# Graph network on one core: indirect stores of messages given a bound on their goals

## The chip, the cores and the metric

The kernel runs on one core of a Trainium2 chip. The metric is the device time of that core in microseconds (us), from the start of the program to its end; lower is better.

## The reference

A graph of 12,500 nodes with 48 features and 212,500 edges goes through four layers, each followed by a sum with its input and a layer norm. All of them gather values of source nodes and add them up at destination nodes (or the other way round in layer 1):

```python
def _L0_gnn_ref(node_feat, edge_feat, src, dst, eps):
    m = jax.nn.relu(node_feat[src] + edge_feat)
    neigh = jax.ops.segment_sum(m, dst, num_segments=N_NODES)
    return (1.0 + eps[0]) * node_feat + neigh
# L1: twice  x = segment_sum(w[:, None] * x[c], r)          with w from the degrees
# L2: twice  segment_sum(x[src], dst) @ w_rel + x @ w_root + b
# L3: relu(segment_sum(adj_vals[:, None] * (x @ w)[src], dst) + b)
x = _layernorm(x + _L0_gnn_ref(x, edge_attr_48, src, dst, L0_gnn_eps), axis=-1)
x = _layernorm(x + _L1_gnn_ref(src, dst, x), axis=-1)
x = _layernorm(x + _L2_gnn_ref(x, edge_index, ...), axis=-1)
x = _layernorm(x + _L3_gnn_ref(x, L3_gnn_w, L3_gnn_b, src, dst, edge_weight), axis=-1)
```

So there are six passes over the edges: one "edge" pass (L0, with edge features), four "plain" passes (L1 and L2) and one "weight" pass (L3).

## The kernel before

The nodes are dealt out to 98 blocks of up to 128 (block = node number modulo 98, place in the block = the rest). The edges between one source block and one destination block form a cell. Each cell's edges are packed into **units** of K = 8 slots, and each block's units into **batches** of T = 128 units, one unit on each partition. The number of batches is fixed from the worst case: BATCHES = 370, so U = 370 x 128 = 47,360 units. Counting the reference's edge list by cell gives 30,702 units that hold an edge; every one of the 98 blocks has between 299 and 329 of them in three batches, in the order of the source blocks and in that of the destination blocks. So batches 0 to 293 hold them all (37,632 places, 6,930 of them empty, nearly all in the third batch of each block), and batches 294 to 369 (76 batches) hold none.

The program has three kinds of stages, one after the other:

- **Rank** (about 350 to 2,460 us of the trace): a place is found for each edge, and GpSimd scatters the edge's row to DRAM with 1,664 indirect transfers of 128 rows of 208 bytes (L483).
- **Store stage of each pass.** For each of the 370 batches: SyncE loads the part numbers, broadcast to 128 partitions (`part_row`, 640 KB for GB = 5 batches, two buffers, L401 and L408); VectorE compares them to make a selector (L1230 in plain passes, L1232 in the others); TensorE multiplies selector by node values (L938 or L944); ScalarE and VectorE turn the products into a message tile (`msg`, L692 in plain passes, or `z_row` in the edge pass); GpSimd issues one indirect transfer that writes the tile's 128 rows, each to the row of its unit in the other order (L507, 2,304 bytes a row; L515 in the edge pass, 1,548 bytes a row). The tiles are a ring of RING = 10: batch t + 10 may fill a tile only when the transfer of batch t has landed (`s_store`).
- **Sum stage of each pass.** When all stores have landed, SyncE loads the messages back batch by batch (L416, 288 KB each), VectorE makes one-hots (L1032), TensorE adds up (L966), VectorE reduces (L1296), and GpSimd adds to the block's sum (L532).

The goal of each unit's row is in `goal`. A unit without edges has a goal of U or more: in the source order the shift of a unit whose slots name nobody is U (`shift_rows[:, :, NB:NBX] = U`), in the other order the goal field was preset to U + a number of its own. Both DRAM tensors have 2U rows, the upper U of which no one reads; the rows below U that no unit is sent to hold zeros from a fill at the start. The edge pass in its store stage also loads the edge rows (1,040 KB for five batches, L386), the shifts (L388) and then the part numbers, in this order on SyncE, each after the forming (L1241) of earlier batches.

What the GpSimd program waits for before a store: in plain passes `s_staged[2]`, the last of ScalarE's three copies of that batch; in the weight pass `s_low` and `s_parted` (VectorE L1263 and ScalarE L743); in the edge pass `s_z` (L1241), `s_noted` (ScalarE L714) and once in five batches `s_found`.

Of the kernel before, what the change touches and what calls it, by code (L numbers as in the profile page):

```python
# [6 lines left out]
I32 = mybir.dt.int32  # L7
# [24 lines left out]
U = BATCHES * T  # L32
# [22 lines left out]
def rounds(engine, n, body):  # L55

    body(0)
    with engine.Fori(1, n) as i:
        body(i)


def wait_past(engine, semaphore, count):

    if not isinstance(count, int) or count > 0:
        engine.wait_ge(semaphore, count)


def load_blocks(engine, registers, numbers):

    engine.load(registers, numbers)  # L70
    return [engine.snap(r, min_val=0, max_val=NB - 1) for r in registers]


def gnn_program(nc, x_in, src_in, dst_in, ea_in, w_in, eps_in, w_rel1, w_root1, b1, w_rel2, w_root2, b2,
# [3 lines left out]
    with ExitStack() as ctx:  # L78
# [3 lines left out]
        def sem(name):  # L82
            return ctx.enter_context(nc.semaphore(name))
# [78 lines left out]
        def carve(parts, shape, dt=F32):  # L162
            n = 1
            for k in shape:
                n *= k
            words = -(-n * {F32: 4, I32: 4, BF16: 2, U8: 1}[dt] // 4)
            a = WORK[0:parts, used[0]:used[0] + words]
            used[0] += words
            assert used[0] <= WORK_N, used[0]
            if dt != F32:  # L170
                a = a.bitcast(dt)
            a = a[:, 0:n]
            if len(shape) == 2:
                a = a.rearrange("p (a b) -> p a b", b=shape[1])
            if len(shape) == 3:
                a = a.rearrange("p (a b c) -> p a b c", b=shape[1], c=shape[2])
            return a
# [30 lines left out]
        msg = [carve(128, [K, W3], BF16) for _ in range(RING)]  # L208
# [12 lines left out]
        z_row = [H[:, j * ZROW:(j + 1) * ZROW] for j in range(RING)]  # L221
# [55 lines left out]
        s_store = [sem(f"messages_stored{c}") for c in range(RING)]  # L277
# [50 lines left out]
        def plain_before(q):  # L328

            return BATCHES * sum(kind == "plain" for _, kind in PASSES[:q])  # L330

        def cut_before(q):
            return BATCHES * q - plain_before(q)
# [110 lines left out]
        @block.gpsimd  # L444
        def _(pool):
            pool.iota(meta_w[:, :, META - 1], [[T, BATCHES]], base=U, channel_multiplier=1).then_inc(s_const, 1)
            pool.iota(lane_ck, [[1, NBX], [0, CI]], base=0, channel_multiplier=0,
                      allow_small_or_imprecise_dtypes=True).then_inc(s_const, 1)
            pool.iota(here[:, :], [[1, 1]], base=0, channel_multiplier=1,
                      allow_small_or_imprecise_dtypes=True).then_inc(s_const, 1)  # L450
            pool.memset(ident[:, :], 1.0).then_inc(s_const, 1)
            pool.memset(ident_b[:, :], 1.0).then_inc(s_const, 1)
            pool.wait_ge(s_const, 5)
            for m in (ident, ident_b):
                pool.affine_select(out=m[:, :], in_=m[:, :], compare_op=ALU.is_equal, fill=0.0, base=0,
                                   pattern=[[1, 128]], channel_multiplier=-1).then_inc(s_const, 1)
            pool.memset(ones[:, :], 1.0).then_inc(s_const, 1)
            pool.memset(minus1[:, :], -1.0).then_inc(s_const, 1)
            pool.memset(before[:, :], 1.0).then_inc(s_const, 1)
            pool.memset(later[:, :], 0.0).then_inc(s_const, 1)  # L460
            pool.iota(lane[:, 0:NB], [[1, NB]], base=0, channel_multiplier=0,
                      allow_small_or_imprecise_dtypes=True).then_inc(s_const, 1)
            pool.iota(lane_mk, [[1, P], [0, K]], base=0, channel_multiplier=0,
                      allow_small_or_imprecise_dtypes=True).then_inc(s_const, 1)
            pool.iota(batch_no[:, :], [[1, BATCHES]], base=0, channel_multiplier=0,
                      allow_small_or_imprecise_dtypes=True).then_inc(s_const, 1)
            pool.wait_ge(s_const, 14)
            pool.affine_select(out=before[:, :], in_=before[:, :], compare_op=ALU.is_gt, fill=0.0, base=0,
                               pattern=[[1, 128]], channel_multiplier=-1).then_inc(s_const, 1)
            pool.affine_select(out=later[:, :], in_=later[:, :], compare_op=ALU.is_gt, fill=-1024.0, base=0,  # L470
                               pattern=[[-1, 128]], channel_multiplier=1).then_inc(s_const, 1)

            sum_regs = [pool.alloc_register(f"sum_block{k}") for k in range(BLOCKS)]

            def scatter_rows(i):
                for g in range(RB):
                    pool.wait_ge(s_at, i * RB + (g + 1))
                    pool.wait_ge(s_meta, i * RB + (g + 1))
                    pool.wait_ge(s_load[g], i * 16 + 16)
                    pool.wait_ge(s_filled, 32)  # L480
                    pool.sem_inc(s_pool_turn, 1)
                    for j in range(RC):
                        pool.indirect_dma_start(  # L483
                            rows_dram, bass.IndirectOffsetOnAxis(ap=at_stage[g][:, j:j + 1], axis=0),
                            row_buf[g][:, j, :], None).then_inc(s_scat[g], 16)

            rounds(pool, TURNS, scatter_rows)

            pool.wait_ge(s_filled, 32)
            pool.iota(meta_w[:, :, META - 1], [[T, BATCHES]], base=0, channel_multiplier=1).then_inc(s_const, 1)  # L490

            pool.wait_ge(s_const, 17)

            for q, (d, kind) in enumerate(PASSES):
                if q == 0:
                    pool.wait_ge(s_zeroed, 32 * FILLS)
                if q == 1:
                    pool.wait_ge(s_mcopied, BATCHES)
                for t in range(BATCHES):
                    c = t % RING  # L500
                    if kind != "edge":
                        if kind == "plain":
                            pool.wait_ge(s_staged[2], t + 1 + plain_before(q))
                        else:
                            pool.wait_ge(s_low, t + 1 + cut_before(q))
                            pool.wait_ge(s_parted, t + 1)
                        pool.indirect_dma_start(  # L507
                            unit_dram, bass.IndirectOffsetOnAxis(ap=goal[1 - d][:, t:t + 1], axis=0),
                            msg[c].rearrange("p k f -> p (k f)"), None).then_inc(s_store[c], 16)
                    else:  # L510
                        if t % GB == 0:
                            pool.wait_ge(s_found, t // GB + 1)
                        pool.wait_ge(s_z, t + 1 + cut_before(q))
                        pool.wait_ge(s_noted, t + 1)
                        pool.indirect_dma_start(  # L515
                            z_dram, bass.IndirectOffsetOnAxis(ap=goal[1 - d][:, t:t + 1], axis=0),
                            z_row[c].bitcast(I32), None).then_inc(s_store[c], 16)

                if q == 0:
                    pool.memset(AGG, 0.0).then_inc(s_cleared, 1)  # L520
                pool.wait_ge(s_cleared, q + 1)

                def add_sum(t, b):

                    n, c = t + q * BATCHES, t % RING
                    if kind != "edge":
                        pool.wait_ge(s_reduced, (t + plain_before(q)) // 2 + 1)
                    else:
                        pool.wait_ge(s_taken, t + 1 + cut_before(q))
                    wait_past(pool, s_added, n)  # L530
                    o = AGG[:, ds(b * D, D)]
                    pool.tensor_tensor(o, o, pair_sum[c // 2][:, c % 2, :], ALU.add).then_inc(s_added, 1)  # L532

                for t in range(BATCHES + LAG):
                    u = t - LAG
                    if u >= 0 and u % BLOCKS == 0:
                        its_block = load_blocks(pool, sum_regs[0:min(BLOCKS, BATCHES - u)], batch_block[d][0:1, u:min(u + BLOCKS, BATCHES)])
                    if u >= 0:
                        add_sum(u, its_block[u % BLOCKS])
                if q < len(PASSES) - 1:  # L540
                    pool.wait_ge(s_agg, q + 1)
                    pool.memset(AGG, 0.0).then_inc(s_cleared, 1)
# [849 lines left out]
```

## Time and profile before

| | us |
|---|---|
| median of 3 runs | 8579.29 |
| lowest, highest | 8573.34, 8597.21 |
| span of the profiled execution | 8586.9 |
| GpSimd busy | 5235.2 (61%) |
| VectorE busy | 6964.6 (81%) |
| indirect stores of plain and weight passes, L507, 1,850 | 2001.8 |
| indirect stores of the edge pass, L515, 370 | 395.7 |

The profiled execution took 8586.9 us, 7.6 us above the median of the runs and inside their range. Times below are from that execution, in microseconds from the start of its span. The shares of the page are means over stages that have different limits, so the stages are read one by one.

### The profile page before, as it was taken

The page shows a single profiled execution, that of the slowest core. Times are in us where ns is not written, and L with a number is a line of the kernel's source. Part 1 is how long each engine was busy: PE and PEld are TensorE (multiplying, and loading weights), DVE is VectorE, ACT ScalarE, POOL GpSimd, SP SyncE. Part 2 cuts the span into 40 slices and gives each one's busy share as a digit, 9 for nine tenths or more (in the row PEclk, how much of TensorE's full clock was granted, in tenths as well). Part 3 has the DMA queues.
Part 4 walks back from the last instruction along what each step waited for, and adds up shares of the span by engine and source line. Part 5 has one row for each costly group of instructions (what it writes and reads, how often), then busy time and mean ns, then how long its engine had stood idle before and what let it go on. Part 6 is the DMA issues. An engine that isn't in the chain of part 4 may idle for free. (4 is left out here: it accounts for less than half of the span.)

```text
span 8586.9 us, 220516 instructions
## 1 busy us (share of the span) xinstructions
PE 6442.4 (75%) x65965; PEld 5307.0 (62%) x65965; DVE 6964.6 (81%) x11424; ACT 4628.0 (54%) x13918; POOL 5235.2 (61%) x6131
## 2 busy tenths in 40 slices
PE   8998989999954444999567766766677667677777
PEld 8875666666644444899455655655566546666666
DVE  6666666666655655999989999999898999899996
ACT  0266666666655555544893099119903990399900
POOL 0277777777754444433676577657755776488863
PEclk9966555555555555555779988987799789855597
DMA  9577778763346666444799899979997999566695
GB/s 364 94 221 212 209 208 220 213 184 92 92 136 231 228 232 228 131 122 108 265 335 343 311 323 336 347 260 336 336 347 258 336 335 353 205 230 231 228 340 192
DMA packets 1102379, 2097.87 MB, mean 244 GB/s; under 512 B 392650, under 2 KB 570826, under 8 KB 1101610
## 3 DMA queue, kind: packets, MB, share of 16 engines
q1 hardware_dynamic: 774326, 1166.49, 45.0%
q0 software_dynamic: 224928, 663.45, 20.2%
q10 hardware_dynamic: 102612, 261.44, 9.2%
q8 instruction: 279, 4.57, 0.2%
q14 instruction: 234, 1.92, 0.1%
HBM read 1162.29 MB, written 928.60 MB: 243 GB/s over the span
## 5 line engine op out<-in xcount | busy, mean ns | idle before, releaser
L507 POOL DMA_INDIRECT messages_in_parts<-WORK,goal x1850 | 2001.8, 1082 | 724.0 <-issue 417.4
L483 POOL DMA_INDIRECT edge_rows<-WORK x1664 | 1610.3, 968 | 869.0 <-issue 471.6
L1230 DVE TENSOR_TENSOR WORK<-WORK,psum 128x1024 bf16<-128x1024 uint8 x1480 | 1694.6, 1213 | 178.5 <-DMA WORK<-parts_by_slot 156.0
L692 ACT CAST WORK<-psum 128x432 bf16<-128x432 f32 (+1 forms) x4440 | 1736.9, 566 | 153.5 <-PE psum L938 145.2
L938 PE MATMUL psum<-BIG,WORK 128*128 x11840 | 1245.0, 266 | 760.1 <-DVE WORK L1230 696.5
L532 POOL TENSOR_TENSOR BIG<-BIG,WORK 128x48 f32 x2220 | 1196.1, 539 | 989.7 <-ACT WORK L708 389.3
L938 PEld LDWEIGHTS psum<-BIG,WORK 128*128 128x128 bf16 x11840 | 956.3, 116 | 1048.5 <-issue 1044.0
L1032 DVE TENSOR_TENSOR WORK<-lane_k,slot_part 128x1024 bf16<-128x1024 bf16 x2220 | 1549.0, 730 | 3.9 <-PE psum L938 3.9
L966 PE MATMUL psum<-WORK 128*128 128x144 bf16 x14800 | 1261.1, 236 | 334.6 <-DVE WORK L1032 273.3
L944 PE MATMUL psum<-BIG,WORK 128*128 x17760 | 938.1, 215 | 720.2 <-DVE WORK L1232 700.2
L966 PEld LDWEIGHTS psum<-WORK 128*128 128x128 bf16 x14800 | 1101.7, 147 | 494.3 <-issue 385.2
L944 PEld LDWEIGHTS psum<-BIG,WORK 128*128 128x128 bf16 x17760 | 819.9, 116 | 838.1 <-issue 795.2
L562 ACT ACTIVATE BIG<-psum,minus 128x128 f32<-128x128 f32 (+3 forms) x1664 | 876.8, 527 | 455.7 <-PE psum L854 407.6
L852 PE MATMUL psum<-WORK 99*128 99x128 bf16 (+3 forms) x1664 | 744.6, 449 | 163.3 <-ACT BIG L562 151.3
L1232 DVE TENSOR_SCALAR WORK<-WORK,here 128x1024 bf16<-128x1024 uint8 x740 | 560.5, 758 | 374.3 <-DMA WORK<-parts_by_slot 374.1
L845 PE MATMUL psum<-place,WORK 99*128 99x99 f32 x3328 | 768.1, 407 | 0.1
L854 PE MATMUL psum<-WORK 99*128 99x128 bf16 (+3 forms) x1664 | 756.1, 454 | 0.0
L515 POOL DMA_INDIRECT whole_messages<-BIG,goal x370 | 395.7, 1069 | 572.9 <-DVE BIG L1241 320.7
L845 PEld LDWEIGHTS psum<-place,WORK 99*128 99x128 f32 x3328 | 706.2, 312 | 0.3 <-ACT WORK L570 0.3
L1097 DVE TENSOR_TENSOR WORK<-WORK,psum 99x1024 bf16<-99x1024 bf16 x416 | 507.9, 1221 | 224.0 <-DMA WORK<-blocks_by_edge 195.6
L570 ACT CAST WORK<-WORK 99x512 f32<-99x512 bf16 x416 | 256.6, 617 | 660.5 <-DVE WORK L1032 646.9
L720 ACT ACTIVATE BIG<-WORK 128x1024 bf16<-128x1024 bf16 x370 | 391.0, 1057 | 373.0 <-DVE WORK L1232 341.4
(183 smaller groups left out, 9964.1 us busy)
## 6 DMA issues: line engine op xcount, KB each, us to landing
WORK<-messages_in_parts SPq DMA_DIRECT2D x1850, 288.0 KB, 4.5
WORK<-parts_by_slot SPq DMA_DIRECT2D x444, 640.0 KB
messages_in_parts<-BIG ACTq DMA_DIRECT2D x37, 2880.0 KB
WORK<-blocks_by_edge SPq DMA_DIRECT2D x416, 256.0 KB
edge_rows<-BIG ACTq DMA_DIRECT2D x1, 76960.0 KB, 243.1
BIG<-edge_rows SPq DMA_DIRECT2D x74, 1040.0 KB
BIG<-whole_messages SPq DMA_DIRECT2D x370, 193.5 KB, 2.4
whole_messages<-BIG ACTq DMA_DIRECT2D x37, 1920.0 KB
```

Of the source, the lines that this page charges most:

```text
L483: pool.indirect_dma_start(rows_dram, bass.IndirectOffsetOnAxis(ap=at_stage[g][:, j:j + 1], axis=0), row_buf[g][:, j, :], None).then_inc(s_ ...
L507: pool.indirect_dma_start(unit_dram, bass.IndirectOffsetOnAxis(ap=goal[1 - d][:, t:t + 1], axis=0), msg[c].rearrange("p k f -> p (k f)"), ...
L532: pool.tensor_tensor(o, o, pair_sum[c // 2][:, c % 2, :], ALU.add).then_inc(s_added, 1)
L562: act.activation(junk[:, 0:(j + 1) * P], bank[2 + j % 2][:, 0:(j + 1) * P], ACT.Relu, bias=minus1[:, :], accum_out=rank[g][:, j:j + 1]).th ...
L692: act.copy(msg[c][:, 3 * b:3 * b + w, :].rearrange("p k f -> p (k f)"), spread_bank(c, 3 * b)[:, 0:w * W3]).then_inc(s_staged[b], 1)
L845: m = pe.matmul(bank[1][:, j * NBX:(j + 1) * NBX], ohT_f[r][:, j * P:(j + 1) * P], place[:, :], start=True, stop=True)
L854: pe.matmul(b[:, upto], ohT[r][:, j, SRC, :], ohT[r][:, 0:j + 1, SRC, :], start=False, stop=True).then_inc(s_eq, 1)
L938: m = pe.matmul(o, select[c % GB][:, k, :], V3[:, ds(b * W3, W3)], start=True, stop=True)
L944: m = pe.matmul(o, select[c % GB][:, k, :], V3[:, ds(b * W3 + f * D, D)], start=f == 0, stop=f == 2)
L966: m = pe.matmul(sum_bank(c), onehot[c % GB][:, :, k], msg[c][:, k, :], start=k == 0, stop=k == K - 1)
L1032: return v.tensor_tensor(out_, lanes, ids.unsqueeze(1).to_broadcast(list(out_.shape)), ALU.is_equal)
L1230: m = v.tensor_tensor(SEL[c % GB], part_row[c // GB][:, c % GB, :], here_p.to_broadcast([128, T * K]), ALU.is_equal)
```

## The change

Both indirect transfers of messages, L507 and L515, get a bound of U - 1 on the goal, and a goal above it isn't an error: that row is not transferred. Nothing else in the program changes: no instruction is added, removed or moved on any engine, and the order, the semaphores and the waits are the same. The scatter of the rank stage (L483) carries no bound before or after.

```diff
@@ -506,7 +506,7 @@
                         pool.indirect_dma_start(
                             unit_dram, bass.IndirectOffsetOnAxis(ap=goal[1 - d][:, t:t + 1], axis=0),
-                            msg[c].rearrange("p k f -> p (k f)"), None).then_inc(s_store[c], 16)
+                            msg[c].rearrange("p k f -> p (k f)"), None, bounds_check=U - 1, oob_is_err=False).then_inc(s_store[c], 16)
@@ -514,7 +514,7 @@
                         pool.indirect_dma_start(
                             z_dram, bass.IndirectOffsetOnAxis(ap=goal[1 - d][:, t:t + 1], axis=0),
-                            z_row[c].bitcast(I32), None).then_inc(s_store[c], 16)
+                            z_row[c].bitcast(I32), None, bounds_check=U - 1, oob_is_err=False).then_inc(s_store[c], 16)
```

## Rows read from the trace of the kernel before

**Rows 1.** Page, part 5: line, engine, names, count | busy us, mean ns | idle before.

```profile
L507 POOL DMA_INDIRECT messages_in_parts<-WORK,goal x1850 | 2001.8, 1082 | 724.0 <-issue 417.4
L483 POOL DMA_INDIRECT edge_rows<-WORK x1664 | 1610.3, 968 | 869.0 <-issue 471.6
...
L515 POOL DMA_INDIRECT whole_messages<-BIG,goal x370 | 395.7, 1069 | 572.9 <-DVE BIG L1241 320.7
```

**Rows 2.** Busy time by window: rank, edge store, plain store, plain sum, weight store.

```profile
core 0: us, PE busy (x) PEld busy (x) DVE busy (x) ACT busy (x) POOL busy (x), PEclk, DMA share, GB/s
1500.00:1600.00 100.00, 83.77 (x464) 60.68 (x462) 65.21 (x135) 60.53 (x194) 75.94 (x80) 0.60 0.80 210
2700.00:2800.00 100.00, 48.83 (x944) 43.39 (x945) 61.61 (x136) 54.01 (x148) 40.95 (x39) 0.52 0.71 235
5100.00:5200.00 100.00, 66.33 (x633) 50.42 (x631) 89.97 (x79) 92.17 (x236) 75.99 (x79) 0.81 0.94 337
5600.00:5700.00 100.00, 81.55 (x969) 71.34 (x968) 100.00 (x183) 0.00 (x0) 69.01 (x122) 1.00 1.01 356
7700.00:7800.00 100.00, 71.58 (x1295) 61.22 (x1294) 100.00 (x215) 90.43 (x323) 83.23 (x54) 0.50 0.66 230
```

**Rows 3.** Timeline of GpSimd, plain store stage: start, duration, instruction [idle before].

```profile
5120.51 0.96 POOL L507 DMA_INDIRECT messages_in_parts<-WORK,goal  x1 [0.30 <-issue]
5121.77 0.96 POOL L507 DMA_INDIRECT messages_in_parts<-WORK,goal  x1 [0.30 <-issue]
...
5148.39 0.96 POOL L507 DMA_INDIRECT messages_in_parts<-WORK,goal  x1 [0.30 <-issue]
```

**Rows 4.** Timeline of VectorE in the same 30 us.

```profile
5136.73 11.40 DVE L1230 TENSOR_TENSOR WORK<-WORK,psum 128x1024 bf16<-128x1024 uint8 x10 [1.47 <-DMA WORK<-parts_by_slot]
```

**Rows 5.** Timeline of ScalarE in the same 30 us.

```profile
5138.68 11.60 ACT L692 CAST WORK<-psum 128x432 bf16<-128x432 f32 x30 [1.29 <-PE psum L938]
```

**Rows 6.** Stores issued on GpSimd (L507) from 4120 on: POOL busy (count).

```profile
4120.00:4300.00 180.00, 130.88 (x136) 0.77 0.90 319
...
4120.00:4500.00 380.00, 281.95 (x293) 0.79 0.92 327
```

**Rows 7.** Copies on ScalarE (L692), three a batch, in the same windows.

```profile
4120.00:4300.00 180.00, 161.00 (x413) 0.77 0.90 319
...
4120.00:4500.00 380.00, 346.23 (x887) 0.79 0.92 327
```

**Rows 8.** Edge store stage, timeline of one group of five batches; "SPq" is an issue.

```profile
2892.74 0.75 DVE L1232 TENSOR_SCALAR WORK<-WORK,here 128x1024 bf16<-128x1024 uint8 x1 [4.29 <-DMA WORK<-parts_by_slot]
...
2895.11 0.37 SPq L386 DMA_DIRECT2D BIG<-edge_rows  x1
...
2896.15 0.44 SPq L401 DMA_DIRECT2D WORK<-parts_by_slot  x1
...
2901.76 0.96 POOL L515 DMA_INDIRECT whole_messages<-BIG,goal  x1 [0.31 <-issue]
...
2905.31 0.75 DVE L1232 TENSOR_SCALAR WORK<-WORK,here 128x1024 bf16<-128x1024 uint8 x1 [4.77 <-DMA WORK<-parts_by_slot]
```

**Rows 9.** DMA queues from 2500 to 3350: packets, MB, share of 16 engines.

```profile
q1 hardware_dynamic: 62249, 130.19, 48.6%
q0 software_dynamic: 20679, 64.05, 19.8%
```

**Rows 10.** Timeline of GpSimd, weight store stage and its end.

```profile
8122.11 0.97 POOL L507 DMA_INDIRECT messages_in_parts<-WORK,goal  x1 [0.90 <-issue]
8123.38 1.55 POOL L507 DMA_INDIRECT messages_in_parts<-WORK,goal  x1 [0.30 <-issue]
```

**Rows 11.** End of a plain store stage, all engines.

```profile
4597.73 0.96 POOL L507 DMA_INDIRECT messages_in_parts<-WORK,goal  x1 [0.30 <-issue]
4600.70 5.33 SPq L416 DMA_DIRECT2D WORK<-messages_in_parts  x10
```

**Rows 12.** GpSimd in the sum stage: a short instruction on 128 partitions.

```profile
4607.22 0.45 POOL L532 TENSOR_TENSOR BIG<-BIG,WORK 128x48 f32 x1 [0.25 <-POOL BIG L532]
```

## The prediction

> **What bounds the kernel now.** The change touches only GpSimd's indirect stores, so the first view is the page's list of costly groups: the 1,850 stores of the plain and weight passes are GpSimd's largest item, 2001.8 us at a mean of 1082 ns, and the 370 of the edge pass take 395.7 us more [rows 1]. The second view is the busy time in windows of 100 us, one in each kind of stage [rows 2]. Rank is paced by GpSimd (80 scatters in 100 us) and is not touched. In the sum stages VectorE is busy 100% and the DMA engines too; nothing there is touched either. What remains are the store stages, and there are three kinds.
>
> *Plain store stages* (four, 370 batches each). The window holds 79 stores, 1.27 us a batch; the DMA engines are 94% busy, ScalarE 92%, VectorE 90%, GpSimd only 76% [rows 2]. The reader should not stop at these shares. In the timeline every store takes 0.96 us and the next starts 0.30 us behind it, from 5120.51 to 5148.39 without an exception [rows 3]: 22 intervals in 27.88 us, 1.267 us each. 0.30 us is the smallest gap there is, with nothing waited for, so GpSimd issues as fast as it can, and 370 x 1.267 = 469 us is the length of the stage. VectorE has slack: ten selectors take 11.40 us, then it waits 1.47 us for part numbers that came late through crowded DMA engines; ScalarE's 30 copies of ten batches take 11.60 us [rows 4, 5]. So those two could run at 1.14 and 1.16 us a batch. The two sides are nearly matched: at 4300, ScalarE has done 413/3 = 137.7 batches and GpSimd issued 136; at 4500 it is 295.7 and 293 [rows 6, 7]. The ring of ten never fills. If the feeding side becomes faster, the ring fills and GpSimd's 1.267 us still holds.
>
> *Weight store stage* (370 batches). VectorE is busy 100%, 54 batches in 100 us, 1.86 us each [rows 2]. GpSimd shows the same store at 1.55 us plus 0.30, which is again 1.86; once, right after a longer gap, it took 0.97 [rows 10]. The same instruction takes 0.96 us elsewhere, so here it is stretched by what VectorE does and ends in step with it; I read VectorE as the pace.
>
> *Edge store stage* (370 batches in 74 groups of five). Nobody is saturated in the mean (VectorE 62%, DMA 71%) [rows 2], and it is a chain: SyncE issues the edge rows at 2895.11 and the part numbers, last in its queue, at 2896.15; VectorE waits 4.77 us for them until 2905.31, and a group takes 2905.31 - 2892.74 = 12.57 us. The last of five stores is issued at 2901.76, within that wait [rows 8].
>
> **What the change does, part by part.** Counting the edges by cell gives 30,702 rows to write in place of 47,360: 81.6% in batches 0 to 293, none in the last 76. No instruction appears or goes, on any engine.
>
> *Bytes in the edge stage.* The software queue (the stores) takes 19.8% of the DMA engines' time, against 48.6% for SyncE's loads [rows 9]. Per group that is 0.198 x 12.57 = 2.49 us of all engines. It lies in the same interval as the loads that VectorE waits for. That interval, some 10 us, carries 1,927 KB of loads and 968 KB of stores, 2.96 MB, or 302 GB/s, where a sum stage moves 356 [rows 2]: 85% full, so I count 85% of the engine time saved as time saved. Batches 0 to 293 are 59 groups and save 18.4% of 2.49, 0.46 us each: 27 us. The last 15 groups save it all: 37 us. 0.85 x 64 = 54 us. Bounds: 0, if the part numbers are late from latency alone, and 64.
>
> *Bytes in the plain stages.* The stores move 2,304 x 128 = 295 KB a batch. The part numbers come sooner and VectorE's 1.47 us wait goes. What is late next is GpSimd, at once, since it has no gap to give: worth nothing by itself.
>
> *Bytes in the weight stage.* DMA is 66% busy and VectorE 100% [rows 2]; worth nothing.
>
> *The ends of store stages.* After the last store of a plain stage is issued at 4598.69, the loads start at 4600.70, 2.0 us later [rows 11]. The last 76 stores will carry no data, so the last landing should be shorter. Bounds 0 and 2 us for each of five stages; I take 1, 5 us.
>
> *GpSimd's own time for a store with a bound.* The trace has no such instruction, and everything hangs on it: in the plain stages each 0.01 us on a store is 1,480 x 0.01 = 14.8 us. From below: 0.963 us for 128 rows is the same for rows of 208 bytes (L483, mean 968 ns [rows 1]) and of 2,304 bytes [rows 3], so it goes with the number of rows, not with bytes, and a row costs up to 7.5 ns. If rows that are skipped cost nothing, an empty batch falls to near zero. ScalarE then holds the pace, so the gain ends at 1.267 - 1.16 = 0.107 us, 158 us in all. From above: one more whole pass over the 128 goals would be like the shortest GpSimd instruction on 128 partitions, 0.45 us [rows 12], which is 666 us. The nearest row is the store itself, and I take no difference: 0. A comparison is little beside building a transfer for a row, and I don't count on skipped rows being cheap.
>
> On this point the Trainium skill speaks in two ways. Its page "DMA: Bandwidth & Descriptors" (section "Anatomy of one DMA") calls descriptor generation "small, variable" and says that many descriptors can be emitted before the cost shows. The trace disagrees on the size, since 0.96 us of each 1.267 us is the instruction on GpSimd [rows 3]; by that rule skipping rows would give GpSimd nothing, which is my forecast. The same page (section "SWDGE vs HWDGE vs iDMA") says that GpSimd computes one pair of descriptors per operation. If skipped rows leave theirs out, that is the first rival below.
>
> **The sum.** 54 + 0 + 0 + 5 + 0 = 59 us off. The profiled execution took 8586.9 us and would take 8528; the median of the runs was 8579.3, 7.6 lower, and I forecast from it: 8520.
>
> **The rivals.** *(B) Skipped rows make a store shorter on GpSimd.* For it: duration goes with the number of rows. Then the 76 empty batches and every third batch (about 55% empty) run ahead, the ring evens this out, and the pace falls to ScalarE's 11.60 us per ten batches and a short wait, 1.18 us. 1,480 x 0.087 = 129 us more: 8391. Against it: skipping takes a decision for each row and may break up work now done for many rows at once.
>
> *(C) The bound makes every store longer on GpSimd, and the kernel slower.* Place: the plain store stages, where every gap is already the smallest. Price: an eighth of the time of a row (about 1 ns for a comparison and a branch), 0.12 us a store, 178 us: 8520 + 178 = 8698, and up to 44 us more in the weight stage if VectorE's rhythm doesn't absorb it. It decides from 59 / 1,480 = 0.04 us a store on; above that the change loses. For it: the time of a row is only 7.5 ns, so anything done for each row shows. Against it: most of a store's time may be the writing out of the transfer, beside which the check is hidden.
>
> *(D) The rows are still moved or are replaced by dummy transfers of like cost.* Then nothing changes: 8579.
>
> **How the numbers follow.** A, the forecast, 0.38; B 0.26; C 0.27; D 0.09. A is within 0.3% of before (8553 or more, about what a measurement can't tell from no change) if less than 26 us comes out of the edge stage; I give that 0.05 of its 0.38. C has 0.03 near the point of balance. Faster: 0.33 + 0.26 = 0.59. Same: 0.05 + 0.08 + 0.03 = 0.16. Slower: 0.25. The range from 8380 to 8700 takes in A, D, most of B and the lower half of C, and leaves out about 0.04 below (B at VectorE's pace of 1.14) and 0.14 above.
>
> **What would show it.** The mean of L507 in a plain store stage decides first: 0.96 us for all is A; 0.96 in full batches and clearly less in batches 294 to 369 is B; above 1.0 in full batches is C. The software queue should carry 65% of the former bytes of messages, else D. In the edge stage a group should take 12.2 us and in the last 15 groups some 10. In the plain stages under A, VectorE's wait for part numbers should go while ScalarE starts waiting for landed stores, since the ring fills. The forecast is wrong if the bound moves GpSimd's 0.963 us by more than 0.02 us either way, or if the weight stage leaves its 1.86 us.

## The result: somewhat faster, by half of what was forecast

The changed kernel has a median of 8567.5 us over 20 runs, the kernel before one of 8601.7 us over its 20 runs; the ratio is 0.9965, with a 95% interval from 0.995 to 0.9979. The forecast was 8520 us, 59 us under the median of the three runs that were shown (8579.3). The measured difference is 30 to 34 us in that comparison, and 40 us in a later one (0.9953, 0.9931 to 0.9974). One of that comparison's 12 runs of the changed kernel, at 8784.6 us, was in a slower state; it is in the median of 8575.0 us below but not in the ratio. So the sign was right, and so was the mechanism of the gain; the size was not.

A spread of this program's own has to be known first. Three dense stages stand behind the store and sum stages of the last three passes. In some executions TensorE runs them at a lower clock, which makes each some 20 to 27 us longer, with and without a bound. The medians of few runs move by that much, and below a stage is compared with its like and not span with span.

The costly groups of the page, after (line, engine, names, count | busy us, mean ns | idle before):

```profile
L507 POOL DMA_INDIRECT messages_in_parts<-WORK,goal x1850 | 2018.6, 1091 | 718.6 <-issue 427.2
L483 POOL DMA_INDIRECT edge_rows<-WORK x1664 | 1601.9, 963 | 868.9 <-issue 471.7
...
L515 POOL DMA_INDIRECT whole_messages<-BIG,goal x370 | 377.2, 1019 | 550.6 <-ACT BIG L714 490.9
```

L507 rose from 1082 to 1091 ns [rows 1]. GpSimd did not gain from skipped rows; it lost 9 ns a store. The trace also has something that the sections above rule out (no instruction added): a short MOVE on GpSimd's queue for every store with the bound, which the kernel before doesn't have (line, engine, operation, count: shortest, median, longest ns, first and last start):

```profile
L507 POOLq MOVE  x1850: 29/29/29, 4077.1 to 8146.8; - x185
```

The gap between two stores stays at 0.30 us, so the MOVE itself costs no time there. The plain store stage, first far from its end and then among the last 76 batches, all of whose rows are skipped:

```profile
4199.31 0.97 POOL L507 DMA_INDIRECT messages_in_parts<-WORK,goal  x1 [0.31 <-issue]
4200.58 0.97 POOL L507 DMA_INDIRECT messages_in_parts<-WORK,goal  x1 [0.30 <-issue]
...
4505.91 0.97 POOL L507 DMA_INDIRECT messages_in_parts<-WORK,goal  x1 [0.30 <-issue]
4507.19 0.97 POOL L507 DMA_INDIRECT messages_in_parts<-WORK,goal  x1 [0.30 <-issue]
```

The spacing is 1.28 us in both places, where it was 1.27 [rows 3]. Busy time by window of the edge store stage (twice), the plain store stage, the sum stage and the weight store stage:

```profile
core 0: us, PE busy (x) PEld busy (x) DVE busy (x) ACT busy (x) POOL busy (x), PEclk, DMA share, GB/s
2700.00:2800.00 100.00, 48.52 (x936) 43.03 (x937) 61.44 (x135) 53.90 (x149) 37.83 (x38) 0.55 0.67 221
3300.00:3400.00 100.00, 61.13 (x1226) 54.09 (x1222) 75.19 (x158) 68.31 (x183) 51.08 (x49) 0.55 0.49 159
5100.00:5200.00 100.00, 69.90 (x636) 49.80 (x633) 91.38 (x80) 92.01 (x238) 75.94 (x79) 0.82 0.86 292
5500.00:5600.00 100.00, 81.23 (x963) 71.10 (x964) 100.00 (x182) 0.00 (x0) 58.02 (x121) 1.00 1.01 356
7700.00:7800.00 100.00, 71.83 (x1296) 61.40 (x1296) 100.00 (x216) 90.41 (x322) 83.55 (x55) 0.50 0.59 198
```

Beside [rows 2]: in the plain store stage the DMA engines fall from 94% to 86% and from 337 to 292 GB/s, and GpSimd still issues 79 stores in 100 us. The traffic went, the time did not. In the edge store stage VectorE's share at 2700 is what it was, but at 3300, where whole batches are skipped, it is 75%, since a group of five batches takes less. The kernel before has there:

```profile
3300.00:3400.00 100.00, 47.40 (x919) 42.14 (x919) 57.82 (x127) 53.34 (x146) 40.63 (x39) 0.53 0.70 232
```

The waits from 5000 to 5300 (engine, line <- what it waited for: us, times, longest), in the changed kernel:

```profile
ACT WORK L692 <- DMA messages_in_parts<-WORK,goal: 23.0, 31, 2.1
DVE WORK L1230 <- PE psum L938: 19.6, 25, 1.8
...
DVE WORK L1230 <- DMA WORK<-parts_by_slot: 4.9, 8, 0.9
```

and in the kernel before:

```profile
DVE WORK L1230 <- DMA WORK<-parts_by_slot: 28.3, 37, 1.6
...
ACT WORK L692 <- PE psum L938: 22.2, 35, 1.4
```

VectorE hardly waits for part numbers any more (4.9 us in place of 28.3). Instead the ring of ten message tiles is full, and ScalarE waits for stores to land, as the prediction said; through TensorE this comes back to VectorE.

The whole difference by stage, from the profiles (first to last store of a stage, us):

| | edge store | four plain stores, sum | weight store |
|---|---|---|---|
| before | 940.8 | 1879.4 | 689.6 |
| after | 899.8 | 1886.6 | 691.9 |

Further, the first sum of a plain pass starts 7.3 us after the issue of the last store instead of 8.0. One dense stage (between the third and the fourth plain pass) is some 25 us longer in the profile of after. The rank stage, which has no changed instruction, is 8 us shorter; over all eleven profiles the first store of the edge pass comes between 2506 and 2515 us, with and without a bound at either end, so this is spread. With these two terms the profiled spans differ by 20.9 us only (8586.9 and 8566.0).

### The profile page after: what moved, and what is told of

Its sections match the earlier page's. It is cut to its first block and busy times, and to the rows that moved or that the text cites. A ratio compares the mean times of both kernels' runs of the same rounds, so it can differ in the third digit from the quotient of the medians.

```text
span 8566.0 us, 222736 instructions
## 1 busy us (share of the span) xinstructions
PE 6551.3 (76%) x65965; PEld 5328.0 (62%) x65965; DVE 6974.5 (81%) x11424; ACT 4620.8 (54%) x13918; POOL 5179.0 (60%) x6131
## 3 DMA queue, kind: packets, MB, share of 16 engines
q0 software_dynamic: 224928, 446.16, 14.1%
## 5 line engine op out<-in xcount | busy, mean ns | idle before, releaser
L507 POOL DMA_INDIRECT messages_in_parts<-WORK,goal x1850 | 2018.6, 1091 | 718.6 <-issue 427.2
L483 POOL DMA_INDIRECT edge_rows<-WORK x1664 | 1601.9, 963 | 868.9 <-issue 471.7
L938 PE MATMUL psum<-BIG,WORK 128*128 x11840 | 1303.3, 266 | 685.1 <-DVE WORK L1230 384.8
L692 ACT CAST WORK<-psum 128x432 bf16<-128x432 f32 (+1 forms) x4440 | 1730.5, 598 | 147.5 <-DMA messages_in_parts<-WORK,goal 105.9
L532 POOL TENSOR_TENSOR BIG<-BIG,WORK 128x48 f32 x2220 | 1150.0, 518 | 1029.0 <-DVE WORK L1296 396.4
L938 PEld LDWEIGHTS psum<-BIG,WORK 128*128 128x128 bf16 x11840 | 933.9, 115 | 1054.3 <-issue 954.9
L944 PE MATMUL psum<-BIG,WORK 128*128 x17760 | 939.0, 215 | 675.9 <-DVE WORK L1232 666.7
L944 PEld LDWEIGHTS psum<-BIG,WORK 128*128 128x128 bf16 x17760 | 820.4, 116 | 794.2 <-issue 751.7
L852 PE MATMUL psum<-WORK 99*128 99x128 bf16 (+3 forms) x1664 | 754.6, 455 | 130.8 <-ACT BIG L562 119.5
L854 PE MATMUL psum<-WORK 99*128 99x128 bf16 (+3 forms) x1664 | 766.4, 461 | 0.0
L515 POOL DMA_INDIRECT whole_messages<-BIG,goal x370 | 377.2, 1019 | 550.6 <-ACT BIG L714 490.9
L960 PE MATMUL psum<-BIG,WORK 128*128 128x48 bf16 x2960 | 571.9, 238 | 17.2 <-DVE WORK L1032 15.3
```

What stands on the lines that cost most here:

```text
L483: pool.indirect_dma_start(rows_dram, bass.IndirectOffsetOnAxis(ap=at_stage[g][:, j:j + 1], axis=0), row_buf[g][:, j, :], None).then_inc(s_ ...
L507: pool.indirect_dma_start(unit_dram, bass.IndirectOffsetOnAxis(ap=goal[1 - d][:, t:t + 1], axis=0), msg[c].rearrange("p k f -> p (k f)"), ...
L692: act.copy(msg[c][:, 3 * b:3 * b + w, :].rearrange("p k f -> p (k f)"), spread_bank(c, 3 * b)[:, 0:w * W3]).then_inc(s_staged[b], 1)
L854: pe.matmul(b[:, upto], ohT[r][:, j, SRC, :], ohT[r][:, 0:j + 1, SRC, :], start=False, stop=True).then_inc(s_eq, 1)
L938: m = pe.matmul(o, select[c % GB][:, k, :], V3[:, ds(b * W3, W3)], start=True, stop=True)
L944: m = pe.matmul(o, select[c % GB][:, k, :], V3[:, ds(b * W3 + f * D, D)], start=f == 0, stop=f == 2)
```

## The experiments

**Theory T**: the gain is bytes in the edge store stage, where VectorE waits for part numbers behind other traffic; in the plain store stages GpSimd paces, and the bound costs it time. **Rivals**: the form with a bound is better placed in the edge stage (R); part of the gain is lighter traffic in plain passes (R2); skipped rows are cheap for GpSimd (S); the change lowers TensorE's clock in the dense stages.

### A bound that nothing exceeds, and each half of the change alone

Four kernels on one chip, the kernel before beside them. Each is the kernel before with these lines; the first:

```diff
-                            msg[c].rearrange("p k f -> p (k f)"), None).then_inc(s_store[c], 16)
+                            msg[c].rearrange("p k f -> p (k f)"), None, bounds_check=2 * U - 1, oob_is_err=False).then_inc(s_store[c], 16)
-                            z_row[c].bitcast(I32), None).then_inc(s_store[c], 16)
+                            z_row[c].bitcast(I32), None, bounds_check=2 * U - 1, oob_is_err=False).then_inc(s_store[c], 16)
```

> Both indirect stores carry a bound of 2U - 1, which every goal satisfies: the instruction has its bound, and all rows are written as before. Theory T (the gain is bytes in the edge store stage, the bound itself costs GpSimd about 10 ns a store): the software queue moves 663 MB as before; L507 has a median of 972 ns and a spacing of 1.277 us in plain store stages, each some 471.5 us; the edge store stage is as before, 941 us from first to last store; in total 5 to 10 us slower than before. Rival R (the edge stage is shorter because the form with a bound is itself faster or differently placed on GpSimd, mean 1019 in place of 1069 ns): edge store stage near 900 us without any row skipped, and some 35 us faster than before.

The second has `bounds_check=U - 1` on the `z_row` line (L515) alone:

> The bound of U - 1 on the edge pass's store alone (L515). Theory T: all of the gain and none of the cost: edge store stage 900 us, plain store stages at 1.267 us a store as before; 40 us faster than before, 5 to 8 us faster than with both bounds. Rival R2 (a good part of the gain comes from lighter traffic in the plain passes): less than 30 us faster than before and slower than with both bounds.

the third on the `msg` line (L507) alone:

> The bound of U - 1 on the store of plain and weight passes alone (L507). Theory T: edge store stage 941 us as before; plain store stages 471.5 us each, 1.277 us a store, the ring full and ScalarE waiting for landings; shorter tails of about 0.7 us; in total 3 to 7 us slower than before. Rival R2: faster than before by 10 us or more.

and the fourth is the change itself:

> The change as it is, beside the others on one chip. Theory T: its difference to before is the sum of the differences of the two halves, about -37 us, once the products of the three dense stages (L882) run at the same TensorE clock in both; each of these three stages that falls in the lower clock costs some 27 us and comes and goes between executions of the same kernel. Rival (the change itself lowers the clock there and so loses 27 us): every profile of a kernel with the bound in the plain passes shows more dense stages at the lower clock than those without it.

Measured, medians of 12 runs each against 8615.4 us (35 runs) for the kernel before:

| | median us | ratio (95%) | edge store | five other store stages, sum |
|---|---|---|---|---|
| before (its own profile) | 8615.4 | | 940.8 | 2569.0 |
| bound of 2U - 1 on both | 8635.3 | 1.0018 (0.9998 to 1.0038) | 955.6 | 2585.4 |
| U - 1 in the edge pass | 8568.0 | 0.9944 (0.9921 to 0.9966) | 900.6 | 2565.3 |
| U - 1 in the other passes | 8627.7 | 1.0017 (0.9998 to 1.0036) | 953.5 | 2578.6 |
| the change | 8575.0 | 0.9953 (0.9931 to 0.9974) | 897.9 | 2583.7 |

The page of the kernel with the bound that nothing exceeds, then of the one with the edge pass alone:

```profile
q0 software_dynamic: 224928, 663.45, 20.1%
...
L507 POOL DMA_INDIRECT messages_in_parts<-WORK,goal x1850 | 2021.8, 1093 | 722.1 <-issue 413.4
...
L515 POOL DMA_INDIRECT whole_messages<-BIG,goal x370 | 375.5, 1015 | 607.8 <-ACT BIG L714 532.9
```
```profile
q0 software_dynamic: 224928, 637.73, 19.6%
...
L507 POOL DMA_INDIRECT messages_in_parts<-WORK,goal x1850 | 1997.4, 1080 | 724.9 <-issue 409.9
...
L515 POOL DMA_INDIRECT whole_messages<-BIG,goal x370 | 379.0, 1024 | 550.0 <-ACT BIG L714 485.8
```

What follows. *The bound costs*: with all 663 MB still written, L507 takes 1093 ns instead of 1082 [rows 1], and the five store stages are 16 us longer, where 5 to 10 were expected (the plain stages take 473 to 474 us each, not 471.5). The 95% interval of the timings includes 1, so it is the stages that show this: the four plain ones sum to 1876 to 1880 us in the five profiles with full stores and no bound on them, and to 1887 to 1895 in the four with one. *R falls*: L515's mean is down to 1015 ns with this bound too, but the edge store stage isn't shorter (955.6). With this order of loads that mean goes with the MOVE and not with skipping: the kernel of the next section has a bound, skips all rows, has no MOVE, and its L515 has a mean of 1077 ns. *R2 falls*: the bound in the other passes saves most of the bytes and no time; the five stages are 10 us longer and the run isn't faster (12 us slower by the medians, where 3 to 7 were expected). *The edge pass alone is all of the gain*: its edge store stage is 40 us shorter than in the profile of before and 51 us shorter than the mean of the five that store every row there in this order of loads, and its store stages elsewhere are those of before. The two halves, -47 and +12 us by the medians, make -35; the change measured -40. The medians of the second and the fourth are 7 us apart, and their intervals overlap, so that half of the change is the better kernel only by the sum of parts, not by a timing that separates them.

On the dense stages' clock: each of them has its matrix products on one line. First the busy time of that line in the first and the third of them in the kernel before, then in the changed kernel (us, PE busy (count), PEld busy (count), granted clock, DMA share, GB/s):

```profile
6570.00:6610.00 40.00, 23.62 (x196) 23.49 (x196) 0.88 0.00 1
8490.00:8570.00 80.00, 42.77 (x196) 43.40 (x196) 0.50 0.00 0
```
```profile
6520.00:6590.00 70.00, 42.78 (x196) 43.42 (x196) 0.52 0.00 0
8470.00:8540.00 70.00, 40.34 (x196) 40.90 (x196) 0.53 0.00 0
```

The same 196 products take 23.6 us when the granted clock is mostly 2.4 GHz and 42.8 at 1.2. Of the three stages the lower clock was granted in one (before), two (after), two, one, two and three (in the order of the table, without its first row). The kernel with the bound in the edge pass alone had one, as before, and the three with the bound on L507 had two or three. That looks like the rival, but four kernels of the next sections, without a bound on L507, had three, two, two and one. Nor do timings bear it out: the runs lie in groups some 26 us apart (before 8586 to 8596, 8605 to 8625 and 8634 to 8650, with 7, 17 and 11 of 35 runs; with the bound on L507 alone 8599 to 8605, 8625 to 8638, 8655 and 8659, with 3, 7 and 2 of 12), and the slowest group is no fuller with the bound. It is a spread of all of them; whether the change shifts its weights a little stays open.

### No row stored in the edge pass

```diff
-                            z_row[c].bitcast(I32), None).then_inc(s_store[c], 16)
+                            z_row[c].bitcast(I32), None, bounds_check=0, oob_is_err=False).then_inc(s_store[c], 16)
```

> The bound of the edge pass's store is 0, so that no message of the edge pass is written at all (this part of the computation is left out; everything else runs). Theory T (a group's time in the edge store stage goes with the bytes that share the DMA engines with the part numbers): a group takes what it takes in the last 15 groups with the bound of U - 1, 10.6 us in place of 12.8, in the whole stage: edge store stage about 790 us in place of 900, and L515 still lasts 0.97 to 1.02 us. By the prediction's price (2.49 us of engine time a group, 85% of it on the path): 941 - 74 x 2.1 = 785 us. Rival L (latency sets the group and bytes hardly count; the last 15 groups are short for another reason, for example that their batches are empty): 12.7 us in the first 59 groups as before, the stage near 890 us.

Measured: 8465.3 us (one run, beside 8615.5), edge store stage 772.8 us. VectorE's waits in the middle of the stage, then the DMA queues from 2500 to 3250:

```profile
2904.11 0.75 DVE L1232 TENSOR_SCALAR WORK<-WORK,here 128x1024 bf16<-128x1024 uint8 x1 [2.65 <-DMA WORK<-parts_by_slot]
...
2914.52 0.75 DVE L1232 TENSOR_SCALAR WORK<-WORK,here 128x1024 bf16<-128x1024 uint8 x1 [2.61 <-DMA WORK<-parts_by_slot]
...
2924.90 0.75 DVE L1232 TENSOR_SCALAR WORK<-WORK,here 128x1024 bf16<-128x1024 uint8 x1 [2.58 <-DMA WORK<-parts_by_slot]
```
```profile
q1 hardware_dynamic: 66255, 138.83, 54.8%
q0 software_dynamic: 22330, 0.20, 1.7%
```

A group takes 10.4 us here; VectorE's wait is 2.6 us where it was 4.8 [rows 8]. Over the whole stage a group is 10.6 us with no bytes stored and about 13.1 without a bound (mean of groups 10 to 50 in the profiles that skip nothing: 12.96 to 13.23): 2.5 us for all bytes of a group, the engine time of 2.49 us that the prediction took from [rows 9], at nearly full price and not at 85%. Theory T holds, L falls. This also settles the last 15 groups of the changed kernel: groups 60 to 70 take 10.7 us there and 13.3 before. (A goal of 0 passes the bound, so one row of the 47,360 may be written.)

One part of the expectation missed: L515 has a mean of 1077 ns, not 970 to 1020. This kernel has no MOVE beside L515, so it shows whether the time that a bound adds to a store is that of the MOVE. L515 here, then in the kernel of the next section, which has no bound at all (shortest, median, longest ns):

```profile
L515 POOL DMA_INDIRECT whole_messages<-BIG,goal x370: 967/1089/1883, 2508.6 to 3281.5; - x185
```
```profile
L515 POOL DMA_INDIRECT whole_messages<-BIG,goal x370: 954/1088/1924, 2506.2 to 3459.1; - x185
```

The shortest store is 13 ns longer with the bound, as in the kernels that have the MOVE (966 to 969 ns). So the added time is in the store itself.

### Fewer rows in a store

```diff
-                            unit_dram, bass.IndirectOffsetOnAxis(ap=goal[1 - d][:, t:t + 1], axis=0),
-                            msg[c].rearrange("p k f -> p (k f)"), None).then_inc(s_store[c], 16)
+                            unit_dram, bass.IndirectOffsetOnAxis(ap=goal[1 - d][0:64, t:t + 1], axis=0),
+                            msg[c][0:64, :, :].rearrange("p k f -> p (k f)"), None).then_inc(s_store[c], 16)
```

> The stores of plain and weight passes send only the upper half of the tile, 64 of 128 partitions, with no bound (half of the messages of these passes is left out). Theory T (GpSimd's time goes with the rows in the instruction, whether they are skipped or not, and GpSimd paces the plain store stages): L507 takes about half, 0.5 to 0.6 us, the spacing falls to ScalarE's 1.16 to 1.2 us and a plain store stage to 430 to 445 us in place of 470; the weight store stage stays at 690 us (VectorE). Some 110 to 160 us less in all. Rival F (a store has a fixed time): L507 stays near 0.96 us and the stages at 470 us.

Measured: 8511.0 us (one run, beside 8615.5), plain store stages 443.0, 442.9, 443.0 and 444.1 us, weight store stage 689.4. The timeline of GpSimd:

```profile
5120.96 0.90 POOL L507 DMA_INDIRECT messages_in_parts<-WORK,goal  x1 [0.30 <-issue]
5122.16 0.90 POOL L507 DMA_INDIRECT messages_in_parts<-WORK,goal  x1 [0.30 <-issue]
```

Half of theory T fell. Half the rows save 63 ns (897 against 960), not half of the time; that the stage fell within the range of 430 to 445 us is luck, since it was to get there by ScalarE's pace. The other half stands firmer than before: the spacing fell by some 0.065 us, still with the gap of 0.30 us, and the stage with it, 370 x 1.20 = 444 us, so GpSimd is the pace of the plain store stages. The weight store stage didn't move, but there the store itself stayed at 1.56 us, so this kernel doesn't test its pace; that VectorE sets it is read from its share of 100% [rows 2].

A second kernel puts several sizes into one program, with and without the bound:

```diff
+                        n = (128, 96, 64, 32)[t % 4]
+                        bound = dict(bounds_check=U - 1, oob_is_err=False) if t % 8 >= 4 else {}
                         pool.indirect_dma_start(
-                            unit_dram, bass.IndirectOffsetOnAxis(ap=goal[1 - d][:, t:t + 1], axis=0),
-                            msg[c].rearrange("p k f -> p (k f)"), None).then_inc(s_store[c], 16)
+                            unit_dram, bass.IndirectOffsetOnAxis(ap=goal[1 - d][0:n, t:t + 1], axis=0),
+                            msg[c][0:n, :, :].rearrange("p k f -> p (k f)"), None, **bound).then_inc(s_store[c], 16)
```

> The stores of plain and weight passes have 128, 96, 64 and 32 rows in turn, four batches without a bound and then four with the bound of U - 1, all in one program (rows of the left-out partitions are not stored). From the run with 64 rows (897 ns against 960 for 128) theory V: a store on GpSimd lasts 831 + 1.03 ns a row: 963, 930, 897 and 864 ns; with the bound each is longer by about 12 ns, either the same for all four sizes (a fixed cost of the bound) or in proportion to the rows (12, 9, 6, 3: a comparison for each row); a store with the bound lasts the same in batches 0 to 293 and in the last 76, where all its rows are skipped. Rival S (skipped rows are cheaper, hidden by something else in full stores): among the last 76 batches the stores with the bound are shorter than in the first.

Measured: 8531.2 us (one run, beside 8622.1). The timeline has the eight kinds in turn, here from the last without a bound on:

```profile
4306.69 0.86 POOL L509 DMA_INDIRECT messages_in_parts<-WORK,goal  x1 [0.30 <-issue]
4307.86 1.00 POOL L509 DMA_INDIRECT messages_in_parts<-WORK,goal  x1 [0.30 <-issue]
4309.17 0.93 POOL L509 DMA_INDIRECT messages_in_parts<-WORK,goal  x1 [0.30 <-issue]
4310.40 0.91 POOL L509 DMA_INDIRECT messages_in_parts<-WORK,goal  x1 [0.31 <-issue]
4311.62 0.87 POOL L509 DMA_INDIRECT messages_in_parts<-WORK,goal  x1 [0.30 <-issue]
4312.80 0.97 POOL L509 DMA_INDIRECT messages_in_parts<-WORK,goal  x1 [0.30 <-issue]
```

Means over the first plain store stage (batches 8 to 290, then 296 to 366, where every row above is skipped), ns:

| rows | 128 | 96 | 64 | 32 |
|---|---|---|---|---|
| no bound | 976, 979 | 910, 910 | 911, 910 | 862, 860 |
| bound of U - 1 | 1005, 1008 | 932, 932 | 915, 915 | 880, 882 |

A store of 32 rows costs 0.86 us and one of 128 rows 0.98: most of it is fixed, and the rest goes in steps, so theory V's straight line falls. The bound adds 5 to 29 ns here, neither the same for all sizes nor in proportion (switching between the two forms may be part of it, which isn't shown; in programs with one form it is 9 to 16 ns at 128 rows, by the medians of 963 or 960 ns without and 972 or 976 with it). Skipping doesn't make a store shorter: rival S falls.

### The part numbers ahead of the other loads

The kernel before issues, in the edge pass, the edge rows and shifts for three groups on ahead of the next group's part numbers. This edit turns the two round:

```diff
-                    for g in range(GROUPS):
-                        sp.wait_ge(s_gdram[g % 2], 16 * (g // 2 + 1))
-                        wait_past(sp, s_sel, GB * (g - 1))
-                        load_parts(g // 2, g % 2)
-                        if g + 3 < GROUPS:
-                            load_rows(g + 3)
+                    for g in range(GROUPS + 1):
+                        if g < GROUPS:
+                            sp.wait_ge(s_gdram[g % 2], 16 * (g // 2 + 1))
+                            wait_past(sp, s_sel, GB * (g - 1))
+                            load_parts(g // 2, g % 2)
+                        if 0 < g and g + 2 < GROUPS:
+                            load_rows(g + 2)
```

> No bound. In the edge pass SyncE issues the part numbers of the next group ahead of the edge rows and shifts of three groups on, in place of behind them; nothing is left out. Theory Q (the wait for part numbers is for 1.3 MB of other loads that stand ahead of them in the queue, and for the forming that SyncE waits for before those): VectorE's wait of 4 to 6 us a group mostly goes; the floor of a group is its bytes, 2.96 MB at 356 GB/s = 8.3 us, and VectorE's work, some 8 us; edge store stage 650 to 750 us in place of 941. Rival B (what counts is all bytes of a group, in whatever order): stage within 30 us of 941.

> The same order of loads as in the run before it on this chip, and the bound of U - 1 on the edge pass's store. Theory Q with T: DMA engines are then nearly full in the edge store stage, so the bytes saved still count, most in the last 15 groups: 10 to 50 us less than the same order without the bound. Rival: with the part numbers early, the stage is held by VectorE or TensorE and the bound is worth 0 (or costs 4 us).

Measured: 8408.8 us without a bound, ratio 0.9753 (0.970 to 0.9805), edge store stage 753.4 us; 8372.1 us with the bound on the edge pass's store, ratio 0.9738 (0.969 to 0.9787), stage 707.8 us. Windows of the edge store stage from 2700 to 2800, without and with the bound:

```profile
2700.00:2800.00 100.00, 62.52 (x1190) 54.77 (x1187) 75.99 (x168) 66.94 (x187) 54.99 (x50) 0.57 0.93 296
```
```profile
2700.00:2800.00 100.00, 67.05 (x1302) 59.25 (x1302) 82.26 (x179) 72.58 (x200) 59.23 (x52) 0.57 0.88 291
```

and the new wait from 2600 to 3100, without the bound (engine, line <- cause: us, times, longest):

```profile
ACT slot_part L601 <- DMA WORK<-shifts_by_batch: 140.7, 35, 7.7
...
DVE WORK L1150 <- DMA WORK<-shifts_by_batch: 110.2, 32, 6.0
...
DVE WORK L1233 <- DMA WORK<-parts_by_slot: 2.4, 4, 1.0
```

In the kernel before, the same stretch has:

```profile
DVE WORK L1232 <- DMA WORK<-parts_by_slot: 198.6, 38, 6.3
```

Theory Q holds, though the stage ends just above its 650 to 750 us: of the 941 us, 187 were the order in which SyncE issues the loads. Two things change with that order, the bytes ahead of the part numbers and SyncE's wait for the forming before it issues the edge rows; no run separates them. The wait for part numbers is nearly gone, and a long one for shifts, now the last load in the queue, has come in its place; the DMA engines are 93% busy. With them that full, the bound is worth 46 us of the stage, nearly as much as in the old order, so T holds here too. The kernel with both edits is the fastest measured, 2.6% under the kernel before. The two timings (four runs each) don't part it from the one without the bound; the two stage lengths do.

## Why the prediction was right or wrong

- **What bounds the stages: right.** GpSimd paces the plain store stages at its smallest gap (shown by fewer rows in a store, where the stage shrank by what the store did), VectorE the weight store stage (its share of 100%; no run tests it, and the stage stayed within 2.5 us in all), and the edge store stage is a chain through the part numbers.
- **Bytes of the edge stage, 54 us: right.** 41 us in the profile of the changed kernel; 52 us between the mean of the five profiles that store all rows in the edge pass (940.8, 955.6, 953.5, 953.0 and 955.4) and that of the three with the bound of U - 1 and the old order (899.8, 900.6, 897.9). The profile of before was at the short end of its kind. That the sum of 54 is so near is in part luck, since the discount of 15% isn't there: all of the 2.49 us comes back for a group whose bytes all go, and groups 60 to 70 show 2.6. But the last two intervals between groups save nothing (13.7 us together before, 13.9 to 17.8 with the bound), so that the undiscounted 64 us isn't reached either. The 85% was also taken over 9.8 us; from 2895.11 to 2905.31 [rows 8] it is 10.2 us, which makes 290 GB/s and 82%.
- **Bytes of the plain and weight stages, 0: right.** In the plain stages the waits moved as said.
- **Ends of the stages, 5 us: nearly right**, 0.7 us for the one that I read, 3 to 4 for five.
- **GpSimd's time for a store with a bound, taken as 0: the step that failed.** A bound makes it 9 to 16 ns longer. The kernel with the bound that nothing exceeds shows 16 us over the five stages, the change itself 10 and 15. I had written that each 0.01 us is 14.8 us, and then put the term in the sum at nothing because the nearest row was the store itself; but that row has no bound, so it could not give the term. The sign of being wrong was too coarse for it as well: a move of 0.02 us, which was not reached, would already have been 30 us, half of the gain. "No instruction appears or goes" was wrong too, since each store got a MOVE, but that is not where the time went. What the store does with its bound in those 9 to 16 ns stays open.
- **"A row costs up to 7.5 ns": wrong**, as a reading of one size of store. Equal times for 208 and 2,304 bytes show that bytes don't count, not that rows do. From 64 to 128 rows a store grows by 63 ns, 1 ns a row, and the time of a row is not what is saved: a store with all rows skipped is as long as a full one, which is what B got wrong. So rival B, at 0.26, fell; C, at 0.27, had the right sign for the term and a price some ten times too high.
- **The level.** 52 + 3 - 15 = 40 us is what the parts give, and 40 was measured in the second comparison; the first has 34 between medians. The forecast of 8520 us was 47 us under the measured 8567.5. Of these, 22 lie in its base, a median of three runs that was below that of 20, which no trace of one execution could show; the lower clock in one dense stage more or less is that much. Some 15 are the time of the store with a bound, and the other 10 are small misses and spread.
- D fell: the software queue moved 446.16 MB where it had moved 663.45. Less the 44.3 MB of the rank stage's scatter (1,664 x 128 x 208 bytes), that is 65% of the messages, as said.

## What to carry to other kernels

Skipping rows of an indirect store saves the bytes and none of the issuing engine's time: in this kernel it helped only where transfers share the DMA engines with a load that something waits for, and there its worth was the engine time of the bytes. Where the issuing engine paces, leave the bound off; most of a store's time there is fixed, so fewer stores should count more than emptier ones, which no run here tests. And before saving bytes beside a late load, look at what its own queue issues ahead of it: turning two loads round was worth four times as much as the bound.

## What the runs showed of the hardware

- An indirect store from GpSimd costs 0.86 us for 32 rows, 0.91 for 64 and for 96, 0.98 for 128 in one program with all four sizes; programs with one size show 0.90 for 64 and 0.96 for 128. A gap of 0.30 us comes on top. Rows of 208 bytes (L483, mean 968 ns) and of 2,304 bytes (L507, 963 ns) cost much the same.
- A bound adds 9 to 16 ns to a store of 128 rows. In all kernels but the one with a bound of 0 a MOVE of 29 ns on GpSimd's queue comes with it, at no visible cost.
- Skipped rows still count as packets: the software queue shows 224,928 packets with and without the bound. In the edge pass with nothing stored, 22,330 packets moved 0.20 MB in 1.7% of the 16 engines' 750 us, 9 ns and 9 bytes each. A packet seems to hold two rows, since stores of 64 rows instead of 128 have 32 packets fewer each (165,728 packets in all), so a skipped row would still be some 4 bytes (an estimate).
- In the weight store stage a store shows 1.56 us with and without the bound, and with 64 rows as well, so most of the cost of the bound vanishes in it: the stage takes 690.8 to 691.9 us in the four kernels in which every L507 has a bound and 689.4 to 689.6 in the seven others.
